# An earlier offset chain, its low halves between two images on GpSimd, and a four-piece load

### Which function is being tuned?

```python
x = x + dynamic_conv3x3(groupnorm32(x))       # weights: sigmoid(kernels of this image) * weight
x = x + deformable_block(groupnorm32(x))

def deformable_block(x):
    om = conv3x3(x, w_off) + b_off             # 27 maps: 9 dy, 9 dx, 9 masks
    dy, dx, m = om[:, :9], om[:, 9:18], sigmoid(om[:, 18:])
    sampled = bilinear(x, at rows + dy + ky, at columns + dx + kx) * m
    y = einsum('nckhw,ock->nohw', sampled, w) + b
    return relu(batchnorm(y) * gamma + beta)   # statistics over all images
```

### What was edited?

The offsets are taken from PSUM in slot 4 where it was 5, their high halves made in slot 6 where it was 7, and the nine offset taps on TensorE sit one slot earlier; the turn of the offsets stays in slot 6. On GpSimd the low halves of the offsets go between those of image 0 and image 1 of the second normalization, and the clearing of the empty z part goes to the end of the step. A pair is loaded by four transfers with a semaphore for each piece and buffer; from pair 3 on, two are issued at the old place and two at the end of step 0, behind the store of the offsets, and `stats1` waits for the piece it reads.

```diff
-ROW_CLAMP_AT, OFFSETS_AT, OFFSET_HIGH_AT, TURN_AT = 1, 5, 7, 6
+ROW_CLAMP_AT, OFFSETS_AT, OFFSET_HIGH_AT, TURN_AT = 1, 4, 6, 6
-OFF_TAPS = ((), (), (0, 3), (1, 4, 6, 2), (5, 7, 8), (), (), ())
+OFF_TAPS = ((), (0, 3), (1, 4, 6, 2), (5, 7, 8), (), (), (), ())
...
-        x_ld = [sem(f"x_ld{i}") for i in range(3)]
+        x_ld = [[sem(f"x_ld{i}_{c}") for c in range(CHUNKS)] for i in range(3)]
...
             def x_in(q):
...
-                sp.dma_start(xa[:, q % 3, :], x_d[q]).then_inc(x_ld[q % 3], 16)
+                    for c in range(2):
+                        x_piece(q, c)
+                else:
+                    for c in range(CHUNKS):
+                        x_piece(q, c)
+
+            def x_piece(q, c):
+                at = slice(c * CPX, (c + 1) * CPX)
+                sp.dma_start(xa[:, q % 3, at], x_d[q, :, at]).then_inc(x_ld[q % 3][c], 16)
...
                     sp.dma_start(om_d[g2], om[:, :, :].rearrange("p r w -> p (r w)")).then_inc(s["om_st"], 16)
+                if b == 0 and 3 <= q + 3 < PAIRS:
+                    x_piece(q + 3, 2)
+                    x_piece(q + 3, 3)
...
-                dve.wait_ge(x_ld[q % 3], 16 * (q // 3) + 16)
+                dve.wait_ge(x_ld[q % 3][(448 * c + 447) // CPX], 16 * (q // 3) + 16)
...
-            def b_low(q, c):
+            def b_low(q, c, img):
...
             def projected(q, j):
                 n = ZGROUPS * q + j
                 pool.wait_ge(s["z_a"], n + 1)
                 place(z_part(q, j), zs[:, n % 2, :])
-                if j == ZGROUPS - 1:
-                    place(z_part(q, ZGROUPS), None)
...
-                if b in NORM2 and is_pair(q + NORM2[b][0]):
-                    b_low(q + NORM2[b][0], NORM2[b][1])
+                second = (q + NORM2[b][0], NORM2[b][1]) if b in NORM2 and is_pair(q + NORM2[b][0]) else None
+                if second:
+                    b_low(*second, 0)
                 if g2 is not None:
                     offset_low(g2)
+                if second:
+                    b_low(*second, 1)
                 if b in NORM1 and is_pair(q + NORM1[b][0]):
                     a_low(q + NORM1[b][0], NORM1[b][1])
                 if g1 is not None:
                     for part in z_made(g1)[1:]:
                         projected(*part)
+                    if (g1 // BANDS, ZGROUPS - 1) in z_made(g1):
+                        place(z_part(g1 // BANDS, ZGROUPS), None)
```

More of the change, by code:

```diff
@@ L1336, in a_low @@
                     pool.wait_ge(s["a_lo"], 2 * i + img + 1)
-            def b_low(q, c):
+            def b_low(q, c, img):
                 i = CHUNKS * q + c
                 at = slice(1 + c * CROWS, 1 + (c + 1) * CROWS)
[L1341 to L1348, removed]
+                lo = 64 * img
+                pool.wait_ge(s["b_hi"], 2 * i + img + 1)
+                gp.tensor_tensor(bsp[64 - lo:128 - lo, img, at, 1:1 + 2 * BC].rearrange("p r (b w) -> p r b w", b=2),
+                                 two_blocks(xn2[lo:lo + 64, :]),
+                                 bsp[lo:lo + 64, img, at, 1:1 + 2 * BC].rearrange("p r (b w) -> p r b w", b=2),
+                                 ALU.subtract).then_inc(s["b_lo"], 1)
+                pool.wait_ge(s["b_lo"], 2 * i + img + 1)
             def offset_low(g):
```

### Where does the old version spend its time?

How to read it: one execution, slowest core, us unless ns; L and a number is a source line. 1 busy time by engine, 2 the same in 40 slices (tenths; PEclk the granted TensorE clock), 3 DMA queues, 4 the chain that set the end, 5 groups by cost and what they waited for, 6 DMA issues and landing times. The chain is left out here.

```text
span 1700.5 us, 90291 instructions; the slowest of 8 cores (1686.8 to 1700.5 us)
## 1 busy us (share of the span) xinstructions
PE 1475.5 (87%) x39590; PEld 1092.9 (64%) x39590; DVE 1314.0 (77%) x2187; ACT 1255.0 (74%) x2168; POOL 1172.3 (69%) x1401
## 2 busy tenths in 40 slices
PE   3768989899989989998999999899889899988683
PEld 2336666667666767776676666677666667767572
DVE  6647777888878878787788868778887878867586
ACT  4376777787878878787787878788787778767663
POOL 8266766767877777777677767767776777766650
PEclk9888999999999999999999999999999999999897
DMA  5133232332423223232222323232232322332414
GB/s 162 39 102 89 68 98 68 87 93 67 116 68 96 77 67 106 77 91 82 89 72 78 105 64 102 76 102 73 73 108 65 100 82 62 81 86 67 112 45 120
DMA packets 112462, 145.19 MB, mean 85 GB/s; under 512 B 19900, under 2 KB 100796, under 8 KB 110016
## 3 DMA queue, kind: packets, MB, share of 16 engines
q1 hardware_dynamic: 112064, 139.35, 29.4%
HBM read 32.79 MB, written 49.60 MB: 48 GB/s over the span
## 5 line engine op out<-in xcount | busy, mean ns | idle before, releaser
L674 PE MATMUL Vs<-z,xw 128*28 128x160 f32 x16128 | 691.1, 306 | 37.5 <-issue 20.3
L674 PEld LDWEIGHTS Vs<-z,xw 128*28 128x28 f32 x16128 | 481.5, 109 | 139.8 <-ACT xw L877 33.5
L1115 DVE TENSOR_TENSOR prod<-Vs,wy 128x480 f32<-128x480 f32 x672 | 428.4, 648 | 174.8 <-PE Vs L674 173.3
L869 ACT ACTIVATE dist<-Db 128x448 f32<-128x448 f32 (+1 forms) x560 | 280.9, 502 | 161.9 <-PE Db L649 159.4
L1127 DVE TENSOR_REDUCE yp<-prod 128x32 f32<-128x1440 f32 x224 | 370.3, 1653 | 7.7
L1383 POOL COPY z<-zs 32x504 f32<-32x504 f32 x612 | 351.3, 582 | 30.5
L575 PE MATMUL Cv<-asp,dw 128*32 128x448 f16 x5040 | 346.8, 360 | 10.5 <-issue 5.0
L877 ACT ACTIVATE xw<-dist 128x448 f32<-128x448 f32 (+1 forms) x560 | 303.0, 541 | 17.8
L649 PE MATMUL Db<-oh,sel 128*32 128x224 f16 x4032 | 205.2, 268 | 101.8 <-POOL oh L1354 93.4
L1333 POOL TENSOR_TENSOR asp<-xn,asp 64x784 f16<-64x784 f32 x128 | 208.9, 1632 | 101.8 <-ACT asp L817 94.9
L1344 POOL TENSOR_TENSOR bsp<-xn,bsp 64x896 f16<-64x896 f32 x128 | 234.3, 1831 | 40.5 <-ACT bsp L823 32.5
(11 more groups left out here) (143 smaller groups left out, 1719.9 us busy)
## 6 DMA issues: line engine op xcount, KB each, us to landing
bwin<-bsp SPq DMA_DIRECT2D x448, 66.0 KB, 2.1
awin<-asp SPq DMA_DIRECT2D x448, 58.0 KB, 2.0
xa<-in_x SPq DMA_DIRECT2D x16, 1568.0 KB, 7.9
x<-xn SPq DMA_DIRECT2D x64, 392.0 KB, 3.0
offsets<-om SPq DMA_DIRECT2D x112, 128.0 KB, 1.7
x_own<-xa SPq DMA_DIRECT2D x64, 49.0 KB
y_own<-ysb SPq DMA_DIRECT2D x14, 196.0 KB, 3.3
xa<-y_own SPq DMA_DIRECT2D x1, 2744.0 KB, 14.9
```

The lines of the kernel that those rows point to most:

```text
L674: last = mm(dst.rearrange("p (g o k r) -> p g k r o", g=4, o=OWN, k=TROW)[:, :, k, :, :], xw[:, g % 2, m, BLK * r:BLK * r + BLK], z[:, :, ...
L869: f(dist[:, d % 3, :, :].rearrange("p a n -> p (a n)")[:, 0:n], Db[:, 0:n], ACT.Abs).then_inc(s["dist_a"], 1)
L1115: v.tensor_tensor(prod[:, n % 2, :, m * t:m * t + m].rearrange("p (g o) m -> p g o m", g=4), Vs[u % 4][:, 0:4 * OWN * m].rearrange("p (g o ...
```

### How long did it take before?

| what | value |
|---|---|
| time, median of 3 runs | 1708.03 us (1703.04 to 1763.85) |
| the profiled execution, its own time | 1702.31 us |
| its span (slowest core; the cores 1686.8 to 1700.5) | 1700.5 us |
| busy: PE / DVE / ACT / POOL | 87% / 77% / 74% / 69% |
| granted TensorE clock, the eight cores | 0.958 to 0.964 |
| loads of a pair (`xa<-in_x`) | 16, 7.9 us each to landing |

### What was predicted before the run?

The prediction took TensorE to set the pace where the change acts: 93 us of waits less 31 coming back is 62, from 1708 us to about 1646 us, between 1610 and 1692 us; faster by over 2% with 0.74.

### Did it help?

The edit saved 5.9% of the run time.

The kernel after takes 1603.32 us (median; 1602.24 is the fastest) against 1705.97 us for the kernel before on the same chips: a ratio of 0.9409 (95% interval 0.9386 to 0.9432), 102.65 us less. In some executions of either kernel the cores of one half of the chip show a lower granted clock and take longer (one of the four of the kernel after took 1661.57 us): the medians are over all executions, the ratios and their intervals over the others.

What follows compares the result with a forecast made beforehand.

Steps and rivals of the forecast that it cites:

- TensorE sets the pace where it stops for the offset low halves: Where the change acts, TensorE's own work fills 87% of the span; its largest named idle time is this wait.
- nearly all 93 us of stops should go: TensorE's first spread matmul waits for GpSimd's offset low halves, 1.5 us a stop; taking about 1.85 us from ahead removes them.
- a third of it, 31 us, comes back as other waits: Later second low half and ScalarE high half, and VectorE and ScalarE following TensorE only so far, return 31 of 93 us.
- The rival: Delayed second half stalls ScalarE and column distances, four steps a pair, 83 us in all: about 1705 us; within 2%, 0.21.
- this net of 62 us of idle time: Over the whole run, 93 us of TensorE waits less 31 us coming back is 62 us off the time.
- the load is no term: The transfer of a pair adds nothing to the sum, because no row of the profile waits for it.

### Why was the prediction right in direction and too small?

**The cause.** The order of the calls in GpSimd's queue is the main cause. With GpSimd's part alone put into the old kernel (offset low halves between the two images of the normalization, the clearing of the empty z part last) it took 1611.65 us against 1703.52: 92 of the 103 us. With both image halves put back ahead of the offsets in the new kernel, and nothing else, it took 1704.45 us, all of the gain lost. With only the clearing put back it took 1630.04 us, 27 us more than the new kernel; the two losses add up to more than the gain, so they are not shares of it. The earlier slots alone made the old kernel slower, 1751 to 1755 us.

**That TensorE sets the pace where it stops for the offset low halves, and that nearly all 93 us of stops should go: right.** They went from 93.4 to 7.6 us. The Trainium skill, "PSUM — Partial Sum Buffer", section "Engine vs sequencer instructions", states that GpSimd's queue is strictly first in, first out; the trace agrees, as the offset low halves of 1.29 us started only when 3.74 us of other low halves, and in one step 2.21 us of clearing, had ended.

**That a third of it, 31 us, comes back as other waits: right in kind, too large.** The third was a guess from no row. 19.7 us came back, 9.5 for ScalarE's tents, 7.5 for its distances, 10.6 for VectorE's range check, less 7.9 saved on `om`. TensorE's idle time fell by 66.1 us (225.0 to 158.9) where 62 us was forecast. The rival, that the delayed second half would stall ScalarE for up to 83 us, did not come: TensorE's two waits for ScalarE grew by 17 us together. They grew by 28.5 us with GpSimd's part alone.

**That this net of 62 us of idle time is the change of the time: this step failed.** The sum took TensorE's busy time as fixed, so a term was put at nothing. It fell by 33.9 us, from 1475.5 to 1441.6, with the same matmuls, and with the idle time that makes the 100.0 us between the two spans. It goes with the same order of calls: with both image halves put back ahead of the offsets in the new kernel, busy time was 1474.0 us again.

The granted clock accounts for part of it. In the old trace the clock goes to half while TensorE stands at 833 us, and over 6 us of matmuls then run at half speed; in the middle of the new run it is at 1.00 throughout. Span times the missing clock, doubled, is time at the lower level: 1700.5 x 0.039 x 2 = 133 us before and 1600.5 x 0.022 x 2 = 70 us after. Half of the difference, 31 us, is the most that the clock can have made of the busy time, as for some of that time TensorE stood still. By pairs of images, TensorE is busy for 91.2 us a pair before and 88.8 after, and for 90.0 us in the 12 of 55 old pairs that ran at clock 1.00. So about half of the 2.4 us goes with the clock; what made the other 1.2 us, at equal clock, is not shown.

The Trainium skill, "TensorE: Matmul & The Clock Gate", section "HAM oscillation — how this bites in real kernels", tells of a kernel whose waits kept sending the engine back to half rate, and prices that at half of the time spent there, which here gives the same 31 us as an estimate. The traces agree with it as an upper end; no run here parts this price from the stops that go with it.

In time, the mean pair went from 99.2 to 92.6 us, and the 12 old pairs at clock 1.00 took 97.35 us. So at equal clock 4.8 of the 6.6 us are gained, and up to 1.8 us a pair goes with the clock, some 30 us over 16 pairs. "Up to", because a long stop both lengthens a pair and can lower its clock. Extra matmuls on constants in the old kernel were meant to raise the clock and leave the stops' cause, but they stood one step ahead of the long stops: 65.6 us of them cost 8 us of time (1711.69 against 1703.8), with the stops 29.6 us shorter and TensorE's own work 28.1 us less. That does not tell what the clock is worth by itself, which stays open.

**That the load is no term: not tested alone.** GpSimd's part without slots and load came to 1611.65 us, so both together are worth some 8 us, which is not clear of noise: the intervals of the two ratios (0.941 to 0.9482 and 0.9386 to 0.9432) overlap.

### What carries over to other kernels?

When a short piece on a secondary engine releases the busiest engine, look at what stands ahead of it in that queue, and put it between long pieces that wait for their own inputs anyway. Do this before moving producers earlier: here the earlier producers alone cost some 50 us, and behind the right order slots and load together were worth some 8 us of the 103, not clear of noise. A row of waits shows idle time only: putting one call back cost 105.9 us of span, where the row grew by 81.0 us and TensorE's busy time by 32.4 us. So look at the busy time at either clock, and put that into the range. When work is to be put into a stop, see in the trace that it stands in the step that stops, before its time is read as an answer.

### What did the runs show that was not expected?

- TensorE's clock fell to half during a stand of 2.27 us that followed a stop of 0.51 us, and stayed there for over 6 us of unbroken work (834 to 840 us of the old trace).
- 65.6 us of extra matmuls, mostly in steps without a stop, made the old kernel only 8 us slower (1711.69 us against 1703.8): the stops behind them became shorter, and at a mean clock of a pair of 0.9945 where it was 0.979 TensorE's own work took 28 us less.
- 2.21 us of clearing per pair, some 35 us over 16 pairs, cost 27 us more in front of the offsets than at the end of the step.
